# Two-layer graph attention on one core: layer 1's bound handed over in group 2, other order of the first turns and stores, two blocks scored by TensorE, the unread products taken out

## The chip, the cores and the metric

The kernel runs on one core of a Trainium2 chip. The metric is device time in microseconds (us) of one execution. The profiled execution is another one, taken by the hardware profiler; it took 519.26 us, of which the span from the first to the last instruction is 516.6 us.

## What is computed

Two attention layers over a graph of 4096 nodes with 128 features each, both with the same adjacency matrix (4096 x 4096 int32, few entries set). Cut to what matters:

```python
# layer 0
h = inlayer2 @ W.T + b
f1 = h @ w1 + b1;  f2 = h @ w2 + b2
coefs = softmax(leaky_relu(f1[:, None] + f2[None, :], 0.01) + mask(adj), axis=-1)
x = layernorm(x + coefs @ x)
# layer 1
h = x @ W
s1 = h @ a[:128];  s2 = h @ a[128:]
att = softmax(where(adj > 0, leaky_relu(s1[:, None] + s2[None, :], 0.2), -1e12), axis=1)
x = layernorm(x + elu(att @ h))
```

A row of the matrix without neighbours gets the mean of all rows. The kernel writes the exponent of a leaky ReLU of a sum as max(r[i], t[j]) times a factor of j, so that one weight is a maximum and a product with the mask byte.

## The kernel before

**Tiling.** The 4096 target rows are four groups of 1024 columns, and there are two layers: eight segments (`seg` 0 to 7). A segment walks over 32 source tiles (`jt` 0 to 31). For each tile VectorE makes a 128 x 1024 tile of weights (`make_weights`, L894; in segment 0 its first four tiles are made in two halves, `make_first`, L902), into a ring of four tiles, and TensorE multiplies it with the tile's values, two products of 512 columns each, which the profile shows as four matmuls of fp32 (`products`, L1227, and `first_products`, L1209, for the halves). TensorE's accumulators hold a whole segment.

**The mask.** The adjacency matrix comes in 64 chunks of 1 MB, each in two halves, into three slots (SP's queue, L346). A chunk's half is loaded when the mask of the chunk three before it has been made, since it takes its slot. ScalarE makes bytes of it (`make_mask_half`, L549, two per chunk), TensorE turns it (`turn_mask`, L1145, four matmuls), ScalarE stores it (`store_mask`, L561). Four source tiles of a segment need two chunks: tiles 0 to 3 the chunks 0 and 1, tiles 4 to 7 the chunks 2 and 3, and so on. In segment 0 the place of the turns among the products is written out by hand (`FIRST_TURNS`: after which tile which chunk is turned); later a chunk is turned after every second tile.

**The start.** The features of layer 0 (eight blocks of 512 rows) are loaded, then chunks 0 and 1, two blocks of x, and further chunks with three larger loads of x between them, all in SP's queue. VectorE scores blocks 2 to 7 with `u0_rows` (L800, 24 instructions). TensorE turns blocks 0 and 1 (L1129) and scores block 0 (L1135); GpSimd multiplies the four tiles of block 1 (L427) and ScalarE sums each of them (L567). The extremes of the scores go through TensorE (L1173, L1177, L1178) and give the layer's bound; from it come the factors (ScalarE L577, L578), the first half row of r (VectorE L829, ScalarE L582) and the second (turned scores L1170, copied by ScalarE L572, GpSimd L432, ScalarE L586). `keep_busy` issues products of 256 columns that nobody reads (L1151): two ahead of the first real work, one behind it, three behind `turn_mask(0)`.

**Values and the bound of layer 1.** VectorE makes the values of tiles 0 to 7 (L838), GpSimd those of tiles 8 to 31 (L439, 24 instructions). Behind them GpSimd sums x (L452, L456, L458, L460), which the mean needs, and then takes a square root with `pow` for layer 1's bound (L464, `bound1`). VectorE turns that into `bound_n[1]` and `bound_t[1]` in `part_bound1` (L876, L877), which stands in VectorE's order behind the weights of tile 27 of segment 0. The first reader is ScalarE's `make_factors(0)`, in the second half of segment 1's schedule. All engines run their instructions in the order of the program, and wait on semaphores.

```python
                if jt == 24:
                    keep_u1()
                if jt == 27:
                    part_bound1()
```

Of the kernel before, what the change touches and what calls it, by code (L numbers as in the profile page):

```python
# [6 lines left out]
def gat_resnorm_pair_kernel(  # L7
# [38 lines left out]
    P = 128  # L46
# [24 lines left out]
    with ctx:  # L71
# [76 lines left out]
        terms = small(28, 24)  # L148
        terms_pool = feat_t[:, 2 * BLOCK:3 * BLOCK]

# [60 lines left out]
        s1_rows_kept = sem("s1_rows_kept")  # L211
        pool_terms_made = sem("pool_terms_made")
        pool_scored = sem("pool_scored")
        second_r_args_made = sem("second_r_args_made")
# [63 lines left out]

        CONSTS = 5

        TURNED = (0, 1)
        BY_TENSOR = (0,)
        BY_VECTOR = (2, 3, 4, 5, 6, 7)
# [129 lines left out]
        def _(pool):  # L413
# [5 lines left out]
            G.memset(ones, 1.0).then_inc(const_ready, 1)  # L419
            G.memset(x_parts, 1.0).then_inc(const_ready, 1)  # L420
            G.memset(half_neg[:, :], -0.5).then_inc(const_ready, 1)
            G.memset(half_pos[:, :], 0.5).then_inc(const_ready, 1)

            pool.wait_ge(feat_loaded[1], 16)
            pool.wait_ge(u_rows_kept, 1)
            for t in range(K):
                G.tensor_tensor(terms_pool[:, t * D:(t + 1) * D], feat[:, K + t, :], u0_rows[:, P:2 * P], ALU.mult).then_inc(pool_terms_made, 1)  # L427

# [15 lines left out]
            for k in range(4):  # L444
                if k == 0:
                    pool.wait_ge(x_block_loaded[0], 16)
                    pool.wait_ge(x_block_loaded[1], 16)
                else:
                    pool.wait_ge(x_loaded[k - 1], 16)
                if k == 0:  # L450
                    pool.wait_ge(products_done, 1)
                    G.tensor_tensor(x_parts, lanes[:, 0], lanes[:, 1], ALU.add).then_inc(x_sum_step, 1)  # L452
                else:
                    for u in range(2):
                        pool.wait_ge(x_sum_step, 2 * k - 1 + u)
                        G.tensor_tensor(x_parts, x_parts, lanes[:, 2 * k + u], ALU.add).then_inc(x_sum_step, 1)  # L456
# [68 lines left out]
        def _(act):  # L525
# [10 lines left out]
            A.activation(u_pair[:, :], acc[1][0][:, 0:2], ACT.Copy).then_inc(u_kept, 1)  # L536
            for n in range(len(TURNED)):
                act.wait_ge(feat_turned, n + 1)
# [25 lines left out]
            A.activation(b_col[:, :], misc[0][:, P:P + 1], ACT.Copy).then_inc(b_col_kept, 1)  # L564
            for t in range(K):
                act.wait_ge(pool_terms_made, t + 1)
                ins = A.activation(terms_pool[:, t * D:(t + 1) * D], terms_pool[:, t * D:(t + 1) * D], ACT.Copy,  # L567
                                   accum_out=score0[:, K + t, 1:2])
            ins.then_inc(pool_scored, 1)
            make_mask(0)  # L570
            act.wait_ge(s1_rows_done, 2)
            A.activation(r_rows[:, 0, BLOCK:2 * BLOCK], acc[1][1][:, :], ACT.Copy).then_inc(s1_rows_kept, 1)  # L572
            make_mask_half(1, 0)
# [7 lines left out]
            half = r_rows[:, 0, 0:BLOCK]  # L581
            A.activation(half, half, ACT.Exp, scale=k0).then_inc(r_first_ready, 1)  # L582
            make_mask_half(1, 1)
            act.wait_ge(second_r_args_made, 1)
            half = r_rows[:, 0, BLOCK:2 * BLOCK]
            A.activation(half, half, ACT.Exp, scale=k0).then_inc(r_first_ready, 1)  # L586
            make_mask_half(2, 0)
            store_mask(1)
            make_mask_half(2, 1)
# [86 lines left out]

            for n in range(2, CHUNKS):
                store_mask(n)
# [106 lines left out]
        def _(dve):  # L785
# [20 lines left out]
            dve.wait_ge(score_kept, 2)  # L806
            dve.wait_ge(pool_scored, 1)
            V.tensor_scalar(negated, score0[:, :, 1], -1.0, None, ALU.mult).then_inc(negated_made, 1)
# [32 lines left out]
            def score_first(b):  # L841

                first = (b - BY_VECTOR[0]) * BLOCK
                scratch = terms_pool if b == 1 else terms[:, first:first + BLOCK]
                for t in range(K * b, K * b + K):
# [4 lines left out]
            def make_r_args():  # L850
                dve.wait_ge(s1_kept, len(BY_VECTOR) + 1)
                V.tensor_scalar(factor_r0, score0[:, :, 0], bound_r[:, 0:1], spread[:, 0:1],
                                ALU.add, ALU.min).then_inc(r_args_made, 1)
# [172 lines left out]
            for jt in range(TILES):  # L1026
# [4 lines left out]
                if jt == 4:  # L1031
                    keep_u0(0)
                    dve.wait_ge(u_rows_kept, 2)
                if jt in (5, 7, 9, 11, 13, 14, 15):
                    score_first({5: 1, 7: 2, 9: 3, 11: 4, 13: 5, 14: 6, 15: 7}[jt])
                if jt == 16:
# [3 lines left out]
                if jt == 24:  # L1040
                    keep_u1()
                if jt == 27:
                    part_bound1()
            for seg in range(1, GROUPS):
                for jt in range(TILES):
                    make_weights(seg, jt)
                    if seg == 1 and jt == 3:
                        keep_mean()
                    for b, (add_at, shift_at, score_at) in enumerate(((7, 10, 17), (13, 16, 23))):
                        e = 2 * seg - 2 + b  # L1050
# [68 lines left out]
        def _(pe):  # L1119
# [3 lines left out]
            def turn_features(n):  # L1123
                b = TURNED[n]
                pe.wait_ge(feat_loaded[b], 16)
# [21 lines left out]

            def keep_busy(count):

                for _ in range(count):  # L1150
                    mm(turned[1][:, 0:2 * P], ident[:, :], x_parts[:, 0:2 * P], start=True, stop=True)  # L1151

            pe.wait_ge(const_ready, CONSTS)
            keep_busy(2)
            pe.wait_ge(vec_loaded, 16 * 2)
            turn(misc[0][:, 2 * P:2 * P + 2], vec_rows, ident[0:2, 0:2]).then_inc(vec_turned, 1)
            keep_busy(1)
            pe.wait_ge(w0_loaded, 16)
# [5 lines left out]
            pe.wait_ge(u_kept, 1)  # L1164
            score_features(0)
            pe.wait_ge(biases_loaded, 16 * 3)
            mm(misc[0][:, P:P + 2], b0_row, ones[0:1, 0:2], start=True, stop=True).then_inc(b0_turned, 1)
            mm(acc[1][0][:, :], u_pair[:, 0:1].to_broadcast([P, P]), feat_t[:, 0:BLOCK], start=True, stop=True).then_inc(s1_rows_done, 1)
            pe.wait_ge(feat_t_kept, 2)
            mm(acc[1][1][:, :], u_pair[:, 0:1].to_broadcast([P, P]), feat_t[:, BLOCK:2 * BLOCK], start=True, stop=True).then_inc(s1_rows_done, 1)  # L1170
            pe.wait_ge(extremes_made, 1)
# [7 lines left out]
            turn_mask(0)  # L1179
            keep_busy(3)  # L1180

# [90 lines left out]
            for jt in range(K):  # L1272
                first_products(jt, 0)
                if jt == 1:
                    turn_mask(1)
            mm(misc[0][:, 0:P], w_cols[:, 0:1].to_broadcast([P, P]), w0_sb, start=True, stop=True).then_inc(u_rows_done, 1)

            FIRST_TURNS = {0: 2, 2: 3, 4: 4, 6: 5, 8: 6, 9: 7, 11: 8, 12: 9, 13: 10, 15: 11}
            for seg in range(LAST):
# [76 lines left out]
```

## Time and profile before

| | |
|---|---|
| time, median of 3 runs | 517.33 us (516.75 to 517.34) |
| profiled execution, its own time | 519.26 us |
| its span, mean granted clock of TensorE | 516.6 us, 0.987 |
| TensorE busy with matmuls | 496.7 us, 96% |
| VectorE busy | 426.0 us, 82% |
| ScalarE, GpSimd busy | 239.5 us, 132.6 us |
| HBM traffic | 165 GB/s over the span |

PE is TensorE, PEld its loads of the stationary operand, DVE VectorE, ACT ScalarE, POOL GpSimd, SP SyncE. A busy share is an average over stages that are bound by different things, so the stretches of a timeline count for more than this table. The matrix is loaded in the first half of the span only, with over 380 GB/s in the first tens of microseconds.

### The profile page before, as it was taken

How to read it: one execution, taken by the hardware profiler on the slowest of the kernel's cores; microseconds unless marked ns; L12 is line 12 of the kernel's file. 1: busy time of each engine (PE TensorE's matmuls, PEld its weight loads, DVE VectorE, ACT ScalarE, POOL GpSimd, SP SyncE). 2: the span in 40 equal slices, each digit the busy share in tenths (PEclk: the TensorE clock that was granted, in tenths of full speed). 3: DMA queues.
4: the chain of work that ended last, by engine and by line, in shares of the span. 5: the costliest groups of instructions: out<-in, count | busy, mean ns of one | idle time of the engine just before them, and what ended most of it. 6: DMA issues, size and time to landing. Idle time of an engine off the chain costs nothing.

```text
span 516.6 us, 5004 instructions
## 1 busy us (share of the span) xinstructions
PE 496.7 (96%) x1443; PEld 241.3 (47%) x1443; DVE 426.0 (82%) x862; ACT 239.5 (46%) x440; POOL 132.6 (26%) x111
## 2 busy tenths in 40 slices
PE   7989997999999999999999999999999999999991
PEld 4535543544545454454444444444444444444440
DVE  5789757799968998689987999799988999699434
ACT  4868654667766678667773232023102111023132
POOL 2199991013200041010400633012101130022111
PEclk9899998999999999999999999999999999999997
DMA  8999995888988799888731000101020011001100
GB/s 295 387 387 386 347 325 192 272 303 278 322 300 289 253 301 329 265 291 286 251 103 42 0 22 20 41 1 40 1 81 2 6 35 41 1 0 41 41 20 21
DMA packets 44136, 85.42 MB, mean 165 GB/s; under 512 B 3081, under 2 KB 3662, under 8 KB 44110
## 3 DMA queue, kind: packets, MB, share of 16 engines
q1 hardware_dynamic: 39664, 76.75, 44.0%
q10 hardware_dynamic: 4446, 8.36, 4.6%
q8 instruction: 11, 0.18, 0.1%
q14 instruction: 15, 0.12, 0.1%
HBM read 80.87 MB, written 4.23 MB: 165 GB/s over the span
## 4 chain that ended last, share of the span: by engine, by line
PE 83%; POOL 10%; DVE 2%; DMA 2%; issue 1%; ACT 1%; POOLq 0%; SPq 0%; DVEq 0%; ACTq 0%
PE acc L1227 76%; POOL values L439 7%; PE turned L1145 4%; POOL mask_t L456 2%; DMA mask_t<-in_x_dram 2%; PE misc L1258 1%; DVE mask_t L800 1%; PE misc L1246 1%; PE turned L1151 1%; POOL mask_t L452 0%; POOL adj_in L521 0%; DVE weights L894 0%; POOLq L71 0%; ACT mask L549 0%; DVE r_rows L829 0%
## 5 line engine op out<-in xcount | busy, mean ns | idle before, releaser
L1227 PE MATMUL acc<-weights,values 128*128 128x512 f32 x736 | 331.9, 595 | 4.7 <-DVE weights L894 4.7
L894 DVE SCALAR_TENSOR_TENSOR weights<-r_rows,factor_t,mask_t 128x1024 f32<-128x1024 f32 x184 | 235.6, 1311 | 37.3 <-PE acc L1227 33.7
L1227 PEld LDWEIGHTS acc<-weights,values 128*128 128x128 f32 x736 | 134.2, 191 | 147.6 <-issue 142.5
L549 ACT ACTIVATE mask<-adj_in 128x1024 fp8e4<-128x1024 int32 x128 | 128.1, 1048 | 2.0 <-DMA adj_in<-in_adj_dram 1.8
L1227 PE MATMUL acc<-mask_t,values 128*128 128x512 f32 x272 | 119.0, 592 | 0.0
L894 DVE SCALAR_TENSOR_TENSOR mask_t<-r_rows,factor_t,mask_t 128x1024 f32<-128x1024 f32 x68 | 88.5, 1349 | 4.3 <-PE acc L1227 4.3
L1227 PEld LDWEIGHTS acc<-mask_t,values 128*128 128x128 f32 x272 | 51.4, 190 | 63.1 <-issue 59.8
L470 POOL TENSOR_TENSOR rstd<-variance,half_neg 128x4 f32<-128x4 f32 x16 | 28.7, 1795 | 182.6 <-DVE variance L967 144.0
L561 ACT ACTIVATE mask_t<-turned 128x512 f32<-128x512 f32 x64 | 38.1, 596 | 74.1 <-PE turned L1145 71.7
L1145 PEld LDWEIGHTS turned<-ident,mask 128*128 128x128 f32 x256 | 31.9, 141 | 33.2 <-issue 32.7
L638 ACT ACTIVATE adj_in<-adj_in,shift_n,rstd 128x128 f32<-128x128 f32 x28 | 11.5, 482 | 74.3 <-DVE shift_n L971 74.3
L485 POOL TENSOR_TENSOR adj_in<-adj_in 128x512 f32<-128x512 f32 x7 | 13.5, 1928 | 112.8 <-ACT adj_in L750 112.8
L439 POOL TENSOR_SCALAR values<-mask_t,factor_b 128x127 f32<-128x127 f32 x24 | 37.6, 1580 | 9.3 <-DMA mask_t<-in_x_dram 9.3
L1145 PE MATMUL turned<-ident,mask 128*128 128x128 f32 x256 | 38.5, 273 | 0.0
L632 ACT ACTIVATE agg<-acc 128x512 f32<-128x512 f32 x15 | 8.9, 593 | 55.6 <-PE acc L1227 40.9
L480 POOL TENSOR_TENSOR x_sum<-x_sum,rows 128x128 f32<-128x128 f32 x31 | 25.1, 810 | 26.2 <-ACT rows L638 24.3
L980 DVE SCALAR_TENSOR_TENSOR agg<-rows,u_rows 128x128 f32<-128x128 f32 x64 | 20.3, 369 | 0.3
L638 ACT ACTIVATE rows<-rows,shift_n,rstd 128x128 f32<-128x128 f32 x32 | 13.1, 481 | 5.6 <-DVE shift_n L971 5.6
L750 ACT ACTIVATE adj_in<-adj_in,recip 128x128 f32<-128x128 f32 x28 | 8.9, 390 | 11.4 <-DVE recip L1009 11.4
L456 POOL TENSOR_TENSOR mask_t<-mask_t 128x512 f32<-128x512 f32 x6 | 10.3, 1724 | 0.7
L492 POOL TENSOR_TENSOR rows<-rows,adj_in 128x512 f32<-128x512 f32 x2 | 3.1, 1562 | 28.0 <-ACT adj_in L719 28.0
L995 DVE TENSOR_SCALAR empty<-misc 128x2 f32<-128x2 f32 x14 | 1.5, 150 | 10.4 <-PE misc L1258 10.4
(164 smaller groups left out, 234.0 us busy)
## 6 DMA issues: line engine op xcount, KB each, us to landing
adj_in<-in_adj_dram SPq DMA_DIRECT2D x128, 512.0 KB, 4.6
mask_t<-in_L_gnn_inlayer_dram SPq DMA_DIRECT2D x8, 256.0 KB, 4.8
r_rows<-r_dram ACTq DMA_DIRECT2D x4, 512.0 KB, 4.3
rows<-in_x_dram ACTq DMA_DIRECT2D x8, 256.0 KB, 4.0
x_dram<-rows ACTq DMA_DIRECT2D x8, 256.0 KB, 3.3
adj_in<-x_dram SPq DMA_DIRECT2D x8, 256.0 KB, 2.6
out_dram<-adj_in ACTq DMA_DIRECT2D x7, 256.0 KB, 2.0
mask_t<-in_x_dram SPq DMA_DIRECT2D x3, 512.0 KB, 8.8
```

Of the source, the lines that this page charges most:

```text
L439: G.tensor_scalar(values[:, t, 1:D], x_in[:, t, 1:D], x_in[:, t, 0:1], factor_b[0][:, t:t + 1], ALU.subtract, ALU.mult).then_inc(values_by ...
L456: G.tensor_tensor(x_parts, x_parts, lanes[:, 2 * k + u], ALU.add).then_inc(x_sum_step, 1)
L470: G.tensor_tensor(rstd[:, :], variance[:, :], half_neg[:, :], ALU.pow).then_inc(rstd_made, 1)
L480: G.tensor_tensor(x1_sum[:, :], x1_sum[:, :], rows[e % 2][:, s, :], ALU.add).then_inc(sum_added, 1)
L485: G.tensor_tensor(relu_pos[f % 2], relu_pos[f % 2], flat(rows1[f % 2][:, :, :]), ALU.add).then_inc(resid_added, 1)
L549: A.activation(mask[:, n % 2, h * 2 * BLOCK:(h + 1) * 2 * BLOCK], flat(adj_in[:, n % SLOTS, 2 * h:2 * h + 2, :]), ACT.Relu, scale=BIG, sat ...
L561: A.activation(mask_t[:, g, q, u * BLOCK:(u + 1) * BLOCK], turned[n % 2][:, :], ACT.Copy).then_inc(mask_stored, 1)
L638: ins = A.activation(tiles[:, s, :], tiles[:, s, :], ACT.Identity, bias=shift_n[:, s:s + 1], scale=rstd[:, s:s + 1])
L894: V.scalar_tensor_tensor(place_of(n), r_rows[:, seg % 2, :], factor_t[layer][:, jt:jt + 1], mask_bytes(g, q, k, 0, GROUP), ALU.max, ALU.mu ...
L980: ins = V.scalar_tensor_tensor(agg[:, s * D:(s + 1) * D], rows[e % 2][:, s, :], 1.0, u1_rows[:, k, :], ALU.mult, ALU.mult, accum_out=score ...
L1145: ins = turn(turned[n % 2][:, k * P:(k + 1) * P], words[:, k, :], ident[:, :])
L1227: ins = mm(acc[seg % 2][b][:, :], values[:, jt, :], place_of(n)[:, b * BLOCK:(b + 1) * BLOCK], start=jt == 0, stop=jt == TILES - 1)
```

## The change

- `part_bound1` moves from tile 27 of segment 0 to tile 5 of segment 1 (the second group).
- Block 1 is scored by TensorE like block 0; GpSimd's four products, ScalarE's four sums and VectorE's later four instructions on block 1 (L846 at tile 5) are gone. VectorE's other six blocks of `score_first` now come at tiles 5, 7, 9, 11, 13 and 15.
- The six unread products and the memset of `x_parts` are gone.
- The second half row's scores (L1170) come behind `turn_mask(0)`, and ScalarE's copy of them behind the first half's exponent; ScalarE's store of mask 1 and half of mask 2 come ahead of the second half's exponent.
- Turn 1 comes one tile earlier, turn 3 one tile earlier. ScalarE stores masks 2 and 3 before it makes masks 4 and 5.

```diff
-        CONSTS = 5
-        TURNED = (0, 1)
-        BY_TENSOR = (0,)
+        CONSTS = 4
+        BY_TENSOR = (0, 1)
...
-            G.memset(x_parts, 1.0).then_inc(const_ready, 1)
...
-            for t in range(K):
-                G.tensor_tensor(terms_pool[:, t * D:(t + 1) * D], feat[:, K + t, :], u0_rows[:, P:2 * P], ALU.mult).then_inc(pool_terms_made, 1)
...
                 if k == 0:
-                    pool.wait_ge(products_done, 1)
...
-            for t in range(K):
-                act.wait_ge(pool_terms_made, t + 1)
-                ins = A.activation(terms_pool[:, t * D:(t + 1) * D], terms_pool[:, t * D:(t + 1) * D], ACT.Copy,
-                                   accum_out=score0[:, K + t, 1:2])
-            ins.then_inc(pool_scored, 1)
             make_mask(0)
-            act.wait_ge(s1_rows_done, 2)
-            A.activation(r_rows[:, 0, BLOCK:2 * BLOCK], acc[1][1][:, :], ACT.Copy).then_inc(s1_rows_kept, 1)
             make_mask_half(1, 0)
...
             A.activation(half, half, ACT.Exp, scale=k0).then_inc(r_first_ready, 1)
+            act.wait_ge(s1_rows_done, 2)
+            A.activation(r_rows[:, 0, BLOCK:2 * BLOCK], acc[1][1][:, :], ACT.Copy).then_inc(s1_rows_kept, 1)
             make_mask_half(1, 1)
+            make_mask_half(2, 0)
+            store_mask(1)
             act.wait_ge(second_r_args_made, 1)
             half = r_rows[:, 0, BLOCK:2 * BLOCK]
             A.activation(half, half, ACT.Exp, scale=k0).then_inc(r_first_ready, 1)
-            make_mask_half(2, 0)
-            store_mask(1)
             make_mask_half(2, 1)
             make_mask(3)
...
-            for n in range(2, CHUNKS):
+            store_mask(2)
+            store_mask(3)
+            make_mask(4)
+            make_mask(5)
+            for n in range(4, CHUNKS):
...
-                if jt in (5, 7, 9, 11, 13, 14, 15):
-                    score_first({5: 1, 7: 2, 9: 3, 11: 4, 13: 5, 14: 6, 15: 7}[jt])
+                if jt in (5, 7, 9, 11, 13, 15):
+                    score_first(BY_VECTOR[(jt - 5) // 2])
...
-                if jt == 27:
-                    part_bound1()
...
+                    if seg == 1 and jt == 5:
+                        part_bound1()
...
             score_features(0)
+            score_features(1)
...
-            pe.wait_ge(feat_t_kept, 2)
-            mm(acc[1][1][:, :], u_pair[:, 0:1].to_broadcast([P, P]), feat_t[:, BLOCK:2 * BLOCK], start=True, stop=True).then_inc(s1_rows_done, 1)
...
             turn_mask(0)
-            keep_busy(3)
+            pe.wait_ge(feat_t_kept, 2)
+            mm(acc[1][1][:, :], u_pair[:, 0:1].to_broadcast([P, P]), feat_t[:, BLOCK:2 * BLOCK], start=True, stop=True).then_inc(s1_rows_done, 1)
...
                 first_products(jt, 0)
-                if jt == 1:
+                if jt == 0:
                     turn_mask(1)
...
-            FIRST_TURNS = {0: 2, 2: 3, 4: 4, 6: 5, 8: 6, 9: 7, 11: 8, 12: 9, 13: 10, 15: 11}
+            FIRST_TURNS = {0: 2, 1: 3, 4: 4, 6: 5, 8: 6, 9: 7, 11: 8, 12: 9, 13: 10, 15: 11}
```

## Rows read from the trace of the kernel before

**Rows 1.** The page: busy time, shares of the chain, costliest group.

```profile
PE 496.7 (96%) x1443; PEld 241.3 (47%) x1443; DVE 426.0 (82%) x862; ACT 239.5 (46%) x440; POOL 132.6 (26%) x111
...
PE 83%; POOL 10%; DVE 2%; DMA 2%; issue 1%; ACT 1%; POOLq 0%; SPq 0%; DVEq 0%; ACTq 0%
...
L1227 PE MATMUL acc<-weights,values 128*128 128x512 f32 x736 | 331.9, 595 | 4.7 <-DVE weights L894 4.7
```

**Rows 2.** The chain that ended last, in order of time: start us, us, what.

```profile
64.39 1.87 POOL mask_t L452
...
78.60 0.54 POOL bound L464
...
79.38 1.20 DVE weights L894
...
80.72 5.06 PE acc L1227 x8
...
86.21 3.44 PE acc L1227 x8
...
491.94 12.89 PE acc L1227 x30
```

**Rows 3.** Timeline of TensorE at 80.7 us [idle before, releaser].

```profile
80.72 5.06 PE L1227 MATMUL acc<-weights,values 128*128 128x512 f32 x8 [2.77 <-DVE weights L894]
```

**Rows 4.** Stretches: us, PE, PEld, DVE, ACT, POOL busy, PEclk, DMA share, GB/s.

```profile
12.00:15.20 3.20, 1.50 (x12) 1.40 (x13) 2.23 (x18) 2.88 (x6) 0.00 (x0) 1.00 1.06 384
15.30:18.60 3.30, 3.25 (x7) 1.87 (x7) 3.30 (x9) 3.14 (x6) 2.08 (x1) 0.50 1.05 384
18.70:27.00 8.30, 8.17 (x30) 4.06 (x28) 4.71 (x10) 6.77 (x9) 0.23 (x1) 1.00 1.05 387
...
80.70:83.50 2.80, 2.78 (x4) 1.25 (x5) 2.80 (x3) 0.00 (x0) 0.00 (x0) 0.50 0.97 322
83.50:90.00 6.50, 6.50 (x23) 3.29 (x22) 4.82 (x5) 2.49 (x3) 0.00 (x0) 1.00 0.21 61
```

**Rows 5.** Timeline of TensorE at the start.

```profile
6.16 1.95 PE L1129 MATMUL acc<-ident,mask_t 128*128 128x128 f32 x8
8.04 1.21 PE L1135 MATMUL acc<-u_pair,mask_t 128*128 128x2 f32 x8
...
17.80 2.38 PE L1209 MATMUL acc<-weights,values 128*128 128x512 f32 x4
...
25.41 0.60 PE L1145 MATMUL turned<-ident,mask 128*128 128x128 f32 x4
...
28.43 1.10 PE L1227 MATMUL acc<-weights,values 128*128 128x512 f32 x2 [1.56 <-DVE weights L894]
```

**Rows 6.** Timeline of ScalarE at the start.

```profile
12.37 1.06 ACT L549 ACTIVATE mask<-adj_in 128x1024 fp8e4<-128x1024 int32 x1 [0.29 <-DMA adj_in<-in_adj_dram]
...
14.95 0.33 ACT L577 ACTIVATE factor_b<-mask_t,bound_n 128x32 f32<-128x32 f32 x1
...
24.46 2.00 ACT L549 ACTIVATE mask<-adj_in 128x1024 fp8e4<-128x1024 int32 x2
26.36 0.59 ACT L561 ACTIVATE mask_t<-turned 128x512 f32<-128x512 f32 x1
27.97 1.06 ACT L549 ACTIVATE mask<-adj_in 128x1024 fp8e4<-128x1024 int32 x1 [1.02 <-DMA adj_in<-in_adj_dram]
```

**Rows 7.** Timeline of VectorE at the start.

```profile
6.66 0.54 DVE L800 SCALAR_TENSOR_TENSOR mask_t<-mask_t 128x128 f32<-128x128 f32 x1
...
8.73 0.28 DVE L800 SCALAR_TENSOR_TENSOR mask_t<-mask_t 128x128 f32<-128x128 f32 x1
...
26.98 1.30 DVE L894 SCALAR_TENSOR_TENSOR weights<-r_rows,factor_t,mask_t 128x1024 f32<-128x1024 f32 x1 [2.12 <-ACT mask_t L561]
```

**Rows 8.** Timeline of GpSimd.

```profile
6.57 1.87 POOL L427 TENSOR_TENSOR mask_t<-mask_t 128x128 f32<-128x128 f32 x4 [4.40 <-DVE mask_t L793]
...
26.77 33.63 POOL L439 TENSOR_SCALAR values<-mask_t,factor_b 128x127 f32<-128x127 f32 x21 [9.26 <-DMA mask_t<-in_x_dram]
```

More of the change, by code:

```diff
@@ L148, in gat_resnorm_pair_kernel @@
         terms = small(28, 24)
-        terms_pool = feat_t[:, 2 * BLOCK:3 * BLOCK]
         late = adj_in[:, :, :, :].rearrange("p s k c -> p (s k c)").bitcast(fp32)
@@ L211, in gat_resnorm_pair_kernel @@
         s1_rows_kept = sem("s1_rows_kept")
-        pool_terms_made = sem("pool_terms_made")
-        pool_scored = sem("pool_scored")
         second_r_args_made = sem("second_r_args_made")
@@ L419, in _ @@
             G.memset(ones, 1.0).then_inc(const_ready, 1)
-            G.memset(x_parts, 1.0).then_inc(const_ready, 1)
             G.memset(half_neg[:, :], -0.5).then_inc(const_ready, 1)
             G.memset(half_pos[:, :], 0.5).then_inc(const_ready, 1)
-            pool.wait_ge(feat_loaded[1], 16)
-            pool.wait_ge(u_rows_kept, 1)
-            for t in range(K):
-                G.tensor_tensor(terms_pool[:, t * D:(t + 1) * D], feat[:, K + t, :], u0_rows[:, P:2 * P], ALU.mult).then_inc(pool_terms_made, 1)
             pool.wait_ge(s1_rows_kept, 1)
@@ L536, in _ @@
             A.activation(u_pair[:, :], acc[1][0][:, 0:2], ACT.Copy).then_inc(u_kept, 1)
-            for n in range(len(TURNED)):
+            for n in range(len(BY_TENSOR)):
                 act.wait_ge(feat_turned, n + 1)
@@ L806, in _ @@
             dve.wait_ge(score_kept, 2)
-            dve.wait_ge(pool_scored, 1)
             V.tensor_scalar(negated, score0[:, :, 1], -1.0, None, ALU.mult).then_inc(negated_made, 1)
@@ L843, in score_first @@
                 first = (b - BY_VECTOR[0]) * BLOCK
-                scratch = terms_pool if b == 1 else terms[:, first:first + BLOCK]
+                scratch = terms[:, first:first + BLOCK]
                 for t in range(K * b, K * b + K):
@@ L850, in make_r_args @@
             def make_r_args():
-                dve.wait_ge(s1_kept, len(BY_VECTOR) + 1)
+                dve.wait_ge(s1_kept, len(BY_VECTOR))
                 V.tensor_scalar(factor_r0, score0[:, :, 0], bound_r[:, 0:1], spread[:, 0:1],
@@ L1123, in turn_features @@
             def turn_features(n):
-                b = TURNED[n]
+                b = BY_TENSOR[n]
                 pe.wait_ge(feat_loaded[b], 16)
@@ L1146, in turn_mask @@
                 ins.then_inc(mask_turned, 1)
-            def keep_busy(count):
-                for _ in range(count):
-                    mm(turned[1][:, 0:2 * P], ident[:, :], x_parts[:, 0:2 * P], start=True, stop=True)
             pe.wait_ge(const_ready, CONSTS)
-            keep_busy(2)
             pe.wait_ge(vec_loaded, 16 * 2)
             turn(misc[0][:, 2 * P:2 * P + 2], vec_rows, ident[0:2, 0:2]).then_inc(vec_turned, 1)
-            keep_busy(1)
             pe.wait_ge(w0_loaded, 16)
```

## The prediction, made before the changed kernel was run

> **What bounds the kernel now.** I read the page first: TensorE is busy for 496.7 of 516.6 us, and of the chain that ended last it holds 83%, GpSimd 10% [rows 1]. So TensorE sets the time, and something of GpSimd's does where it doesn't. The page also says that products waited 4.7 us in all for VectorE's weights.
>
> Then the chain in order of time [rows 2]. It runs through GpSimd's values (it waits 9.26 us for the first large load of x and starts at 26.77 us [rows 8]), through its sum of x from 64.39, to the `pow` of `bound1` at 78.60. VectorE's `part_bound1` follows, then a tile of weights (1.20 us), then the product at 80.72. From there to the end the chain is TensorE's alone: products and turns without a gap, down to the last products at 491.94. What is to be seen: the end of the kernel hangs on the moment at which TensorE resumes at 80.72, and that moment hangs on GpSimd and not on TensorE's own start.
>
> The timeline there [rows 3]: TensorE sat idle for 2.77 us. The eight matmuls behind it took 5.06 us, the next eight 3.44 us [rows 2], and the stretches [rows 4] say why: the granted clock was 0.50 from 80.7 to 83.5 us (1.2 GHz) and 1.00 (2.4 GHz) behind it. So the stall costs 2.77 + (5.06 - 3.44) = 2.77 + 1.62 = 4.39 us.
>
> Of the 4.7 us of idle, 1.56 us more stand ahead of tile 4's product at 28.43 [rows 5]; the 0.4 us left are of the same kind one step on (tile 8). VectorE made tile 4's weights at 26.98, after 2.12 us of waiting for ScalarE [rows 7]: mask 3 was turned at 25.41 [rows 5], and stored only at 26.36, since `make_mask(4)` (2.00 us from 24.46) stood ahead of the store [rows 6].
>
> **Part 1: `part_bound1` moved.** The two small VectorE instructions move behind the weights of tile 5 of segment 1, some ten tiles of 1.72 us and more later, at about 95 us; `bound1` is there at 79.2 us as before. Queued behind them in VectorE's order are tile 6's weights; nothing waits by then. Their only reader is `make_factors(0)`, late in segment 1. The stall of 2.77 us and the half clock behind it go: **-4.39 us**. What is late next? GpSimd's sum of x, ahead of the `pow`, is needed by TensorE behind tile 31. Before, that was at 80.72 + 5.06 + 0.44 + 3.44 = 89.7 us; now about 85.3 us, and the sum is ready at 78.6 us: 6.7 us of cover. VectorE needs 1.3 us for a tile of weights [rows 7], TensorE 1.72, so VectorE isn't the next bound.
>
> **Part 2: the scores of block 1 by TensorE.** GpSimd loses its four products (1.87 us [rows 8]). While they ran, four of VectorE's 24 score instructions took 0.54 us instead of 0.28 [rows 7]; that gives VectorE 4 x 0.26 = 1.0 us, and the extremes come 1.0 us earlier. TensorE gets eight more small matmuls (1.21 us for eight [rows 5]), before it has to wait for the extremes. But the gain is stopped at ScalarE. Its factors ran at 14.95 us, directly behind the mask of chunk 1's first half [rows 6], whose data lands one half (524 kB at 384 GB/s [rows 4], 1.37 us) behind the 12.37 us at which ScalarE got chunk 0's second half [rows 6]: 13.74 us, and the mask takes 1.06 us. The first block of x lands two halves and 262 kB later than 12.37, at about 15.8 us (estimated from the same rows), and VectorE's first values need it. So of 1.0 us I keep 0.2: the first products start at 17.6 instead of 17.80 us [rows 5]. Bounds: 0 and 0.4 us. The `score_first` of block 1 (four instructions of VectorE) is gone from a stretch where TensorE, not VectorE, is continuous: nothing.
>
> **Part 3: turns and stores.** TensorE's work from its first product to the end of turn 3 is now 12 matmuls of 512 columns at 0.43 us (3.44 / 8), three turns at about 0.44 and 0.2 us for a row of scores: 6.7 us at the full clock (before, turn 3 stood one tile later). Stored at once and not behind `make_mask(4)`, mask 3 would release tile 4's weights at 17.6 + 6.7 + 0.8 (turn's tail, store) = 25.1 us, against 26.98: 1.9 us of gain, at the full clock. ScalarE pays with masks 4 and 5, made behind the stores: up to 31.3 us instead of 30.4. Turn 4 comes behind tile 4's product at about 30.1 us and finds its mask at 29.3; turn 5 comes at 34 us. SP's loads of chunks 7 and 8, and the x load behind chunk 7, are issued up to 2 to 3 us later, behind some three chunks already queued (3 MB, 8 us at 384 GB/s): hidden. Without this cover turn 4 would stall TensorE by what mask 4 is late; there is 0.8 us of room.
>
> **Part 4: the unread products.** Now TensorE has nothing between the moved row of scores (done about 15 us) and the first product at 17.6 us. Before, unread products filled this stretch: with TensorE busy for 3.25 us of 15.3 to 18.6, at 0.50 of the clock, it had the full clock from 18.7 us on [rows 4]. Their lack takes away no work that anybody waits for, but it delays the clock's return. How much? The nearest row is the stall at 78 us: 2.77 us idle, then 2.8 us of products at half clock. The idle stretch here is alike (2.6 us) behind a stretch that was only half busy (1.50 of 3.2 us [rows 4]). I take 2.8 to 4.5 us at half clock behind 17.6 us, which costs half of that, 1.4 to 2.25 us; I use 1.8. Tile 4's weights then start at 25.1 + 1.8 = 26.9 us, 0.1 us before the old 26.98. Bounds: full clock throughout, -1.9 us; and half clock for 8 us, +2.1 us. The first three unread products lie ahead of real work that waits for loads; the eight turns of features were at half clock anyway (1.95 us for eight against 0.60 for a turn's four [rows 5]). If the half clock then lasts through the scores, the row of scores for the first half is late by up to 0.5 us, which the 1.0 us of part 2 covers.
>
> The Trainium skill, "TensorE: Matmul & The Clock Gate", Part 1, says that the throttled state is the default and that activity releases it, at a moment that falls differently from run to run. By this the clock's return behind 17.6 us would scatter, and executions at either bound, 511.0 and about 514.6 us, would occur beside the likeliest. The trace agrees as far as one execution can: half clock behind idle, full clock behind work.
>
> **From tile 4 to the stall** TensorE is continuous but for the 0.4 us at tile 8, which moves along (turn 5, store, weights). So what tile 4 gains or loses arrives at the end, since GpSimd no longer sets a fixed point. That also makes the new kernel's time depend on the start, as the old one's did not.
>
> **Sum.** Against the profiled execution: 519.26 - 4.39 - 0.1 = 514.8 us (span 516.6 to 512.1). The median of the runs was 517.33, 1.93 us under the profiled one; the same difference gives 512.8 us.
>
> **The rivals**, each as a median:
> - *Full clock at the start.* TensorE's extra scores and the moved row keep its clock up over the short idle time. For it: the row of scores now ends only 2.6 us before the first product. Against it: rows 4, where half-idle stretches ended at 0.50 both times. It gives 517.33 - 4.39 - 1.9 = 511.0 us.
> - *The clock comes back late.* 6 to 8 us at half clock, costing 1.1 to 2.1 us beyond full cover: about 514.2 us. For it: nothing is left to keep TensorE busy before 17.6 us. Against it: continuous work from then on, and 2.8 us sufficed at 83.5.
> - *The stall only changes its name.* Something of GpSimd's other than the bound holds TensorE at the same place, so the move does nothing: 517.3 us. For it, the sum of x is GpSimd's too; against it, 6.7 us of cover.
> - *Slower than before.* TensorE stays at half clock from its first product through tile 3. Its 6.7 + 4 x 0.43 = 8.4 us of work then take 16.9, and tile 4 starts at 34.5 instead of 28.43: +6.1 - 4.4 = +1.7, 519.0 us. It decides from about 12.6 us of half clock on (half of which, less the 1.9 us of part 3, is 4.4). Against it: no stretch of continuous products in the trace is at half clock for over 3.3 us.
>
> **How the numbers follow.** Likeliest case 0.60 (512.2 to 513.5), full clock at the start 0.18, late clock 0.14, stall renamed 0.05, slower 0.03. A change under 0.2% (about 1 us) can't be told from none here. Faster 0.92, same 0.05, slower 0.03. The range 510.8 to 514.6 us takes in the first three but the far end of the late clock.
>
> **What would show it.** In the changed kernel's profile: no gap ahead of the product behind tile 27, granted clock 1.00 there, products waiting for VectorE some 1.9 us in all instead of 4.7 [rows 1]; tile 4's product near 28.3 us; mask 3 stored directly behind its turn; factors still near 14.9 us; granted clock 0.50 for some 3 to 4 us behind 17.6. Wrong would be a new gap near tile 31 (sum of x), tile 4's product after 30.5 us, or turn 4 waiting for ScalarE.

## The result, and the profile after

| | before | after |
|---|---|---|
| median of 6 runs each, same chip | 517.04 us (516.59 to 518.67) | 514.30 us (513.93 to 514.73) |
| profiled execution: its time, span | 519.26, 516.6 us | 514.41, 512.6 us |

The ratio is 0.9943, 95% interval 0.9929 to 0.9958: 2.7 us faster, where 4.5 us were forecast (512.8 us; the range, 510.8 to 514.6, holds the result). From profile to profile the time fell by 4.85 us. So two things are to be explained: what the medians know that the first profile of before did not, and what the new start costs.

The page after; the lines answer to [rows 1] (in the changed kernel L1207 is the product, L881 a tile of weights, L1132 the turn, L889 a half tile of weights):

```profile
PE 495.1 (97%) x1439; PEld 241.1 (47%) x1439; DVE 428.5 (84%) x854; ACT 237.9 (46%) x432; POOL 135.3 (26%) x106
...
PE 95%; DVE 1%; POOL 1%; issue 1%; ACT 1%; DMA 1%; POOLq 0%; ACTq 0%; DVEq 0%
...
L1207 PE MATMUL acc<-weights,values 128*128 128x512 f32 x736 | 330.5, 593 | 0.8 <-DVE weights L881 0.8
```

TensorE now has 95% of the chain and GpSimd 1%; products wait 0.8 us for VectorE instead of 4.7. The place of the stall, TensorE's timeline in the changed kernel (answers to [rows 3]):

```profile
78.01 0.60 PE L1132 MATMUL turned<-ident,mask 128*128 128x128 f32 x4
78.45 3.60 PE L1207 MATMUL acc<-weights,values 128*128 128x512 f32 x8
```

No gap, and 3.60 us for eight matmuls: the product of tile 28 starts at 78.45 instead of 80.72 us. That is 2.3 us earlier, not 2.8, since the start is later. GpSimd's `pow` itself (answers to [rows 2], where it starts at 78.60 and takes 0.54):

```profile
80.14 1.55 POOL L453 TENSOR_TENSOR bound<-bound_sq,half_pos 128x1 f32<-128x1 f32 x1
```

It ends at 81.7 us, 2.6 us later than before, where the prediction said "as before". From the start of L458 (now L447) to the start of the `pow` GpSimd needed 1.22 us before, while VectorE stood still and waited for it, 7.13 us in all, and 2.95 us now, with VectorE making weights throughout (2.94 us in bound_alone, below). So the old wait had also sped up the chain that it waited for. It costs nothing here: `part_bound1` now runs at 91.26 us.

TensorE's timeline at the start (answers to [rows 5]; L1140 is the product with W, L1122 the scores, L1149 the first half's row):

```profile
4.96 0.80 PE L1140 MATMUL misc<-mask_t,w_cols 128*128 128x128 f32 x2 [1.36 <-DMA mask_t<-in_L_gnn_W_dram]
...
7.71 3.55 PE L1122 MATMUL acc<-u_pair,mask_t 128*128 128x2 f32 x16
...
11.70 2.08 PE L1149 MATMUL acc<-mask_t,u_pair 128*128 128x512 f32 x2
...
18.75 1.10 PE L1189 MATMUL acc<-weights,values 128*128 128x512 f32 x2 [0.38 <-DVE weights L889]
...
24.13 1.12 PE L1189 MATMUL acc<-weights,values 128*128 128x512 f32 x2 [0.67 <-DVE weights L889]
...
26.39 0.60 PE L1132 MATMUL turned<-ident,mask 128*128 128x128 f32 x4
...
29.09 1.96 PE L1207 MATMUL acc<-weights,values 128*128 128x512 f32 x4 [0.38 <-DVE weights L881]
```

The two matmuls of 512 columns at 11.70 take 2.08 us, the two at 18.75 only 1.10. The scores and the row behind them are slow too: busy_start below has 1.92 us for the same 16 score matmuls. So, by the durations, TensorE was at 1.2 GHz from the product with W until about 18 us, and at 2.4 GHz for the products. This is the reverse of what I forecast. Tile 4's product starts at 29.09 us (before: 28.43; forecast: 28.3). Who holds it: GpSimd, ScalarE and VectorE in the changed kernel (answers to [rows 6 to 8]):

```profile
19.11 3.52 POOL L422 TENSOR_SCALAR r_rows<-r_rows,bound_r,spread 128x512 f32<-128x512 f32 x1 [17.41 <-ACT r_rows L566]
```

```profile
15.68 0.32 ACT L559 ACTIVATE factor_b<-mask_t,bound_n 128x32 f32<-128x32 f32 x1 [0.87 <-DVE bound_t L808]
...
22.66 0.63 ACT L572 ACTIVATE r_rows<-r_rows 128x512 f32<-128x512 f32 x1 [1.28 <-POOL r_rows L422]
...
27.03 0.60 ACT L550 ACTIVATE mask_t<-turned 128x512 f32<-128x512 f32 x1 [0.42 <-PE turned L1132]
```

```profile
23.33 2.74 DVE L889 SCALAR_TENSOR_TENSOR weights<-r_rows,factor_t,mask_t 128x512 f32<-128x512 f32 x4 [2.48 <-ACT r_rows L572]
...
27.66 1.28 DVE L881 SCALAR_TENSOR_TENSOR weights<-r_rows,factor_t,mask_t 128x1024 f32<-128x1024 f32 x1 [0.82 <-ACT mask_t L550]
```

VectorE waits 2.48 us for the second half row, ScalarE 1.28 us for GpSimd, whose one step took 3.52 us. Products wait only 0.38 us at tile 4, where the forecast kept 1.56, but because the products ahead of it came later. Mask 3 is stored directly behind its turn, as the change means it.

### The profile page after: what moved, and what is told of

Its sections match the earlier page's. It is cut to its first block, busy times and chain, and to the rows that moved or that the text cites. A ratio compares the mean times of both kernels' runs of the same rounds, so it can differ in the third digit from the quotient of the medians.

```text
span 512.6 us, 4974 instructions
## 1 busy us (share of the span) xinstructions
PE 495.1 (97%) x1439; PEld 241.1 (47%) x1439; DVE 428.5 (84%) x854; ACT 237.9 (46%) x432; POOL 135.3 (26%) x106
## 4 chain that ended last, share of the span: by engine, by line
PE 95%; DVE 1%; POOL 1%; issue 1%; ACT 1%; DMA 1%; POOLq 0%; ACTq 0%; DVEq 0%
PE acc L1207 84%; PE turned L1132 5%; PE misc L1238 1%; POOL r_rows L422 1%; PE misc L1226 1%; PE acc L1122 1%; DMA mask_t<-in_L_gnn_W_dram 1%; DVE weights L881 1%; PE acc L1149 0%; PE acc L1189 0%; PE acc L1116 0%; PE acc L1160 0%; POOL adj_in L510 0%; ACT mask_t L550 0%; POOLq L71 0%
## 5 line engine op out<-in xcount | busy, mean ns | idle before, releaser
L1207 PE MATMUL acc<-weights,values 128*128 128x512 f32 x736 | 330.5, 593 | 0.8 <-DVE weights L881 0.8
L881 DVE SCALAR_TENSOR_TENSOR weights<-r_rows,factor_t,mask_t 128x1024 f32<-128x1024 f32 x184 | 239.6, 1336 | 35.3 <-PE acc L1207 33.1
L1207 PEld LDWEIGHTS acc<-weights,values 128*128 128x128 f32 x736 | 133.7, 190 | 142.6 <-issue 136.3
L1207 PE MATMUL acc<-mask_t,values 128*128 128x512 f32 x272 | 119.0, 592 | 0.0
L881 DVE SCALAR_TENSOR_TENSOR mask_t<-r_rows,factor_t,mask_t 128x1024 f32<-128x1024 f32 x68 | 88.5, 1351 | 4.2 <-PE acc L1207 4.2
L1207 PEld LDWEIGHTS acc<-mask_t,values 128*128 128x128 f32 x272 | 51.4, 190 | 63.1 <-issue 59.8
L1132 PEld LDWEIGHTS turned<-ident,mask 128*128 128x128 f32 x256 | 32.1, 142 | 33.7 <-issue 31.7
L1132 PE MATMUL turned<-ident,mask 128*128 128x128 f32 x256 | 39.0, 275 | 0.2 <-ACT mask L538 0.2
L445 POOL TENSOR_TENSOR mask_t<-mask_t 128x512 f32<-128x512 f32 x6 | 11.7, 1958 | 0.7
```

The source lines that it names most:

```text
L881: V.scalar_tensor_tensor(place_of(n), r_rows[:, seg % 2, :], factor_t[layer][:, jt:jt + 1], mask_bytes(g, q, k, 0, GROUP), ALU.max, ALU.mu ...
L1132: ins = turn(turned[n % 2][:, k * P:(k + 1) * P], words[:, k, :], ident[:, :])
L1207: ins = mm(acc[seg % 2][b][:, :], values[:, jt, :], place_of(n)[:, b * BLOCK:(b + 1) * BLOCK], start=jt == 0, stop=jt == TILES - 1)
```

## The experiments

Each kernel ran in five rounds beside the kernel before, on one of three chips: before_again, bound_alone, bound_back and busy_start on the first; after_again, second_by_vector, second_early and turns_as_before on the second; stall_filled and busy_start_and_vector on the third, with the single executions before_third and before_fourth. "Ratio" is to the kernel before on the same chip. "Rest" is the profile's span less the start of tile 4's product; it holds the stall and nothing of the start. "W" is the start of the first product with W.

| kernel | ratio to before (95%) | median | W | tile 4 | span | rest |
|---|---|---|---|---|---|---|
| before (first profile) | | 517.04 | 5.44 | 28.43 | 516.6 | 488.2 |
| after | 0.9943 (0.9929, 0.9958) | 514.30 | 4.96 | 29.09 | 512.6 | 483.5 |
| before_again | 1.0016 (1.0001, 1.0032) | 518.74 | 5.44 | 28.43 | 516.7 | 488.3 |
| bound_alone | 0.9953 (0.9937, 0.9969) | 515.37 | 5.44 | 29.22 | 513.4 | 484.2 |
| bound_back | 0.9970 (0.9959, 0.9982) | 516.39 | 4.35 | 28.48 | 514.1 | 485.6 |
| busy_start | 0.9937 (0.9919, 0.9956) | 515.01 | 5.44 | 27.68 | 511.2 | 483.5 |
| after_again | 0.9947 (0.9935, 0.9960) | 514.55 | 5.30 | 29.43 | 513.0 | 483.6 |
| second_by_vector | 0.9947 (0.9931, 0.9964) | 514.50 | 4.50 | 27.94 | 511.5 | 483.6 |
| second_early | 0.9982 (0.9970, 0.9995) | 516.58 | 4.58 | 30.24 | 513.8 | 483.6 |
| turns_as_before | 1.0017 (1.0004, 1.0031) | 518.25 | 6.14 | 34.32 | 518.0 | 483.7 |
| stall_filled | 0.9989 (0.9971, 1.0006) | 517.50 | 5.45 | 29.37 | 515.8 | 486.4 |
| busy_start_and_vector | 0.9903 (0.9866, 0.9940) | 513.25 | 5.43 | 29.55 | 513.1 | 483.6 |
| before_third, before_fourth | | 517.00, 517.30 (one each) | 5.44 | 28.22, 28.57 | 515.1, 515.4 | 486.9, 486.8 |

The last column is the firmest thing here: 483.5 to 483.7 us in seven profiles of six kernels without the stall that share the rest of the change, whatever their start did. From tile 4 on the new kernel is rigid, as forecast. The columns behind the median come from one execution each, and it isn't always a typical one: for busy_start and second_by_vector it was the fastest of six (513.02 and 513.27 us), for turns_as_before the slowest of eleven (520.10). What an edit is worth in time is therefore read from the ratio.

**before_again**: the kernel before, unchanged. The interval shows how far a kernel can stand from itself here: 1.0001 to 1.0032.

> The kernel before, unchanged, profiled once more. The profiled execution of before took 519.26 us, 2.2 us over the median of its runs, while that of the changed kernel lay on its median. Theory: the stall at tile 28 is a property of every execution, but what follows it differs: in some the granted clock falls to 0.50 behind it (1.6 us more), in some it stays at 1.00. Then this profile shows the same idle time of about 2.8 us ahead of tile 28's product, and either a span near 515 with the clock at 1.00 behind it, or 516.6 with 0.50. Rival: the difference lies outside the span, and span and clock repeat (516.6, 0.50 behind the stall).

Its profile repeats the first: span 516.7 us, idle 2.8 us at tile 28, eight matmuls behind it in 5.09 us. By itself it speaks for the rival; but before_third and before_fourth do not.

**bound_alone**: the move of `part_bound1` and nothing else.

```diff
-                if jt == 27:
-                    part_bound1()
...
+                    if seg == 1 and jt == 5:
+                        part_bound1()
```

> The kernel before with nothing changed but part_bound1 moved to tile 5 of segment 1. Theory A (the move gives all of the gain and the new start costs some 0.7 us of it): no gap ahead of tile 28's product, tile 4's product near 28.4 us, and 513.5 us, some 0.8 us below the changed kernel's 514.3. Theory B (start neutral in the median, as predicted): equal to the changed kernel, 514.3. If the stall costs 4.4 us in the median execution too: 512.6 us.

Measured 0.9953: 2.4 us of the 2.9 us that the whole change gives by the ratio. The chain of waits in this kernel runs through the place of the stall like this:

```profile
78.64 0.44 PE turned L1145 x4
79.08 3.44 PE acc L1227 x8
```

The gap is gone. Tile 4 came at 29.22 us, since in this execution the clock came down early enough to slow the bound's matmuls (L1177 0.58 us, before 0.38) and the turn behind them (1.12, before 0.66). With the stall in place such a delay is without effect: in stall_filled (below) tile 4 came at 29.37 us, and GpSimd's `pow` still at 78.59. Now it counts. Theories A and B of this run can't be told apart: the intervals of bound_alone and of the changed kernel overlap.

**bound_back**: the changed kernel with the bound at its old place (the diff above, reversed).

> The changed kernel with part_bound1 put back behind tile 27 of segment 0. The end then hangs again on GpSimd's chain and not on the start: the gap ahead of tile 28 returns, 2 us or more, and the time is 517 us within 1 us, the same as before although the start differs. Rival: the rest of the change removes the stall by itself (other order, less work on VectorE): 514.3 us.

Measured 0.9970. Tile 28 in this kernel, TensorE's timeline:

```profile
77.40 0.60 PE L1132 MATMUL turned<-ident,mask 128*128 128x128 f32 x4
79.86 3.67 PE L1207 MATMUL acc<-weights,values 128*128 128x512 f32 x8 [1.87 <-DVE weights L881]
```

The stall is back, 1.87 us long, and the clock stays at 2.4 GHz behind it (3.67 us for eight). GpSimd's `pow` started at 77.70 us, 0.9 us earlier than in before, and that is what the stall is shorter by. The rest is 2.1 us over the rigid 483.5. The change's other parts don't remove the stall. So the stall's length depends on GpSimd's chain, and its worst part, the fall of the clock, need not come.

**stall_filled**: before, with TensorE kept at work across the stall.

```diff
+                    if seg == 0 and jt == 27:
+                        pe.wait_ge(mask_stored, 17)
+                        for _ in range(3):
+                            mm(turned[0][:, :], ident[:, :], flat(values[:, 0:K, :]), start=True, stop=True)
```

> The kernel before, with three unread products of 512 columns (2.6 us at full clock) behind the turn after tile 27, where TensorE otherwise sits idle for GpSimd's bound; nothing else is changed, so the product of tile 28 still waits for VectorE until 80.7 us. It takes away the fall of the clock behind the stall and leaves the stall. Profile: clock 1.00 through 80 to 84 us, tile 28's eight matmuls in 3.5 us instead of 5.06, span 515.0. Theory A (the clock fell behind the stall in nearly every execution, as in both profiles): median 1.6 us (0.3%) under before. Theory B (it falls in some executions only, and the profiled ones were such): median within 0.6 us of before.

Measured 0.9989, interval 0.9971 to 1.0006: nearer to theory B. TensorE's timeline in it:

```profile
78.72 2.74 PE L1293 MATMUL turned<-values,ident 128*128 128x512 f32 x6
...
81.29 3.60 PE L1227 MATMUL acc<-weights,values 128*128 128x512 f32 x8
```

The filling ended at about 81.3 us, 0.6 us behind the weights, so it cost a little itself; with that counted, theory A would still have asked for 1 us (0.2%) of gain in the median. The interval holds that too, so the median alone doesn't decide. The spans of all runs speak for B. Of the 62 executions of before that ran beside the other kernels, 46 have a span of 514.4 to 515.7 us and 16 one of 516.0 to 518.4; of the twelve of before_again, four lie at 515.2 to 515.4 and eight at 516.5 to 518.3. The profiles with the fall (516.6 and 516.7) belong to the upper group, which is the smaller one over all; the median execution belongs to the lower. (Why before_again's twelve fall mostly into the upper one stays open; its ratio of 1.0016 comes of it.) The twelve of stall_filled lie at 515.0 to 516.3: none reaches 516.5. That every execution of the upper group had the fall isn't shown. Two more profiles show what the lower group looks like:

**before_third, before_fourth**: the kernel before, one execution each.

> The kernel before once more, for the start of its third profile: in two profiles the clock fell behind the stall. If this third one shows 0.50 behind it and a span of 516.6 as well, the fall is the rule; if it stays at 1.00 the span is 515.0.

> The kernel before a fourth time, for the same question: 516.6 us of span with the clock at 0.50 behind the stall, or 515.0 with 1.00.

TensorE's timeline and the stretch behind the stall in before_third (columns as in [rows 4]):

```profile
80.52 3.67 PE L1227 MATMUL acc<-weights,values 128*128 128x512 f32 x8 [2.78 <-DVE weights L894]
```

```profile
80.70:83.50 2.80, 2.80 (x7) 1.22 (x7) 2.80 (x3) 0.00 (x0) 0.00 (x0) 1.00 0.94 339
```

The same 2.78 us of idle time, and the clock stays at 1.00; before_fourth has 2.77 and 3.67. The spans are 515.1 and 515.4 us, some 1.4 us under the first two. So behind the same gap the clock fell in two profiles of four, and the two without it, at 517.00 and 517.30 us, lie at the median.

**after_again** is the changed kernel once more, the base of second_by_vector, second_early and turns_as_before.

> The changed kernel once more, on the chip of the three runs beside it. It serves as their base. Expected ratio to before 0.994, as measured; in the profile no gap at tile 28. If the clock's phase varies from execution to execution, tile 4's product may move between 27.5 and 30 us, and the span moves with it by the same amount, since nothing but TensorE stands between tile 4 and the end; if the end still hung on GpSimd, the span would stay at 512.6 whatever tile 4 does.

Tile 4 moved by 0.34 us with the landing of W (4.96 to 5.30 us), and the span by 0.4.

**busy_start**: the changed kernel with the first three unread products back: two ahead of the first real work and one behind it (and with them the memset of `x_parts` and the wait of GpSimd's sum).

```diff
+            keep_busy(2)
             pe.wait_ge(vec_loaded, 16 * 2)
             turn(misc[0][:, 2 * P:2 * P + 2], vec_rows, ident[0:2, 0:2]).then_inc(vec_turned, 1)
+            keep_busy(1)
```

> The changed kernel with the three unread products ahead of and behind the first real work put back (the memset of x_parts and the wait of GpSimd's sum with them), the three behind turn_mask(0) left out. Theory: TensorE was at half clock from 5 to 18.6 us in the changed kernel for want of them (16 score matmuls in 3.55 us, the score rows in 2.08 instead of 1.12), so the bound came 1.1 us later and with it the second half row of r. With them the 16 score matmuls take about 2 us, factors start near 14.9 us, VectorE's second halves near 22 instead of 23.3 us, and the time is 513.5 us. Rival: the start is bound by loads and by GpSimd's 3.5 us, so 514.3 us.

```profile
7.59 1.92 PE L1124 MATMUL acc<-u_pair,mask_t 128*128 128x2 f32 x16 [0.34 <-ACT mask_t L530]
...
9.80 2.08 PE L1158 MATMUL acc<-mask_t,u_pair 128*128 128x512 f32 x2
...
27.68 1.96 PE L1216 MATMUL acc<-weights,values 128*128 128x512 f32 x4 [0.38 <-DVE weights L883]
```

The 16 scores take 1.92 instead of 3.55 us, and tile 4 comes 1.4 us earlier in this profile, the fastest of its six executions. But the clock fell again at the end of the scores (2.08 us for the row). By the median the ratio is 0.9937 against 0.9943 and 0.9947: a gain of some 0.4 us that the intervals don't separate from none.

**second_by_vector**: the second half row's arguments on VectorE, from PSUM; GpSimd's step and ScalarE's copy gone.

```diff
+                    if h == 0 and jt == 1:
+                        dve.wait_ge(s1_rows_done, 2)
+                        V.tensor_scalar(r_rows[:, 0, BLOCK:2 * BLOCK], acc[1][1][:, :], bound_r[:, 0:1], spread[:, 0:1],
+                                        ALU.add, ALU.min).then_inc(second_r_args_made, 1)
```

> The changed kernel, with the second half row's arguments made by VectorE straight from the accumulator, behind the second tile's first half; ScalarE's copy and GpSimd's 3.52 us step are gone. Theory: in the changed kernel GpSimd's step (19.1 to 22.6 us) holds the second half's exponent and VectorE's second halves (23.3 us); with a step of 0.8 us on VectorE the second halves start near 22 us and the time falls by about 1 us below the changed kernel. Rival: the masks (chunk 3 lands near 21.7 us, its turn waits for ScalarE) bind at once, gain under 0.3 us.

```profile
18.97 0.80 DVE L1009 TENSOR_SCALAR r_rows<-acc,bound_r,spread 128x512 f32<-128x512 f32 x1
...
21.64 2.74 DVE L883 SCALAR_TENSOR_TENSOR weights<-r_rows,factor_t,mask_t 128x512 f32<-128x512 f32 x4 [0.54 <-ACT r_rows L566]
```

In the profile, the fastest of its six executions, VectorE's second halves start 1.7 us earlier than in the changed kernel's first profile and tile 4 1.15 us earlier, of which 0.46 us is the earlier landing of W. The medians are equal (0.9947 both): alone, it isn't shown to pay.

**second_early**: the second row's scores and their copy where they were.

```diff
+            pe.wait_ge(feat_t_kept, 2)
+            mm(acc[1][1][:, :], u_pair[:, 0:1].to_broadcast([P, P]), feat_t[:, BLOCK:2 * BLOCK], start=True, stop=True).then_inc(s1_rows_done, 1)
             pe.wait_ge(extremes_made, 1)
```

> The changed kernel with the second half row's scores and their copy at their places of before (ahead of the extremes and of chunk 1's mask). GpSimd then starts on it as soon as the bound is there, some 3 us earlier. If the late second row costs the start, the second halves start near 22 us and the time is 0.5 to 1 us lower than the changed kernel's. Against it: the row's 1.7 us at half clock stand ahead of the extremes, so factors and first products come up to 1.7 us later: 514.3 or more.

```profile
13.19 1.92 PE L1151 MATMUL acc<-mask_t,u_pair 128*128 128x512 f32 x2
14.89 0.42 PE L1154 MATMUL misc<-ident,extremes 128*2 128x128 f32 x1
```

The row at half clock stands ahead of the extremes, as its second theory said: 2.0 us slower than the changed kernel beside it. GpSimd's step took 2.08 us here and ended at 19.35, 3.3 us earlier than in the changed kernel; but VectorE's second halves began at 23.73 us all the same, since ScalarE first waited 2.08 us for turn 1, which stood behind late products. So the move of the row is a gain, under this clock, though it delays the row.

**turns_as_before**: the old order of turns and stores in the changed kernel.

```diff
-                if jt == 0:
+                if jt == 1:
                     turn_mask(1)
-            FIRST_TURNS = {0: 2, 1: 3, 4: 4, ...
+            FIRST_TURNS = {0: 2, 2: 3, 4: 4, ...
```

(with it ScalarE's stores of masks 1 to 3 at their old places)

> The changed kernel with the order of turns 1 and 3 and of ScalarE's stores as before (mask 3 stored behind make_mask(4); mask 1 behind the second exponent). As predicted in part 3, the new order is worth up to 1.9 us at tile 4: then this is 1 to 1.9 us slower than the changed kernel. Rival: the second halves of the weights, held by GpSimd, bind as late as the turns: within 0.5 us.

ScalarE and TensorE in this kernel:

```profile
23.85 0.63 ACT L570 ACTIVATE r_rows<-r_rows 128x512 f32<-128x512 f32 x1 [2.72 <-POOL r_rows L422]
24.39 1.04 ACT L538 ACTIVATE mask<-adj_in 128x1024 fp8e4<-128x1024 int32 x1
25.33 0.58 ACT L550 ACTIVATE mask_t<-turned 128x512 f32<-128x512 f32 x1
```

```profile
34.32 1.96 PE L1203 MATMUL acc<-weights,values 128*128 128x512 f32 x4 [1.24 <-DVE weights L877]
```

518.25 against 514.55 us: 3.7 us slower, and with 1.0017 no faster than before (before_again stands at 1.0016), though the stall at tile 28 is gone. ScalarE's store of mask 1 stands behind an exponent that waits 2.72 us for GpSimd. In this profile, the slowest of eleven, TensorE also started on W 0.8 us later than in after_again.

**busy_start_and_vector**: busy_start and second_by_vector together.

> The changed kernel with both edits that helped its start in the profiles: the three unread products ahead of the first scores, and the second half row's arguments made by VectorE. The start chain (product of W, scores, bound, second halves) is then shorter by both: tile 4's product near 27.3 us (29.1 in the changed kernel), span near 510.9, time 0.7 to 1.5 us under the changed kernel, ratio to before 0.992. Rival: from tile 4 on the masks' landings bind (chunk 3 lands near 21.7 us at the earliest), and it equals the better of the two alone, ratio 0.994.

Measured 0.9903 (0.9866 to 0.9940), the lowest ratio. The stretch of 8 to 12 us of its profile, and tile 4:

```profile
8.00:12.00 4.00, 3.89 (x19) 2.28 (x18) 3.97 (x39) 1.23 (x2) 0.00 (x0) 0.72 1.04 372
```

```profile
29.55 1.95 PE L1214 MATMUL acc<-weights,values 128*128 128x512 f32 x4 [0.45 <-DVE weights L877]
```

In the profiled execution the clock fell at about 9.8 us and was low into the first products (six of them took 4.33 us), so its tile 4 is late and its time, 514.88 us, lies at the upper end of its runs (512.1 to 515.0). Its interval and the changed kernel's overlap by a little, and they ran on different chips: that it beats before is shown, that it beats the changed kernel is likely only.

## Why the prediction was right and where it was not

**The stall (part 1): mechanism right, one term too large.** TensorE hung on GpSimd's bound, and moving its reader takes the gap away: bound_alone shows it alone, bound_back shows it return. The cover behind it held, though smaller than forecast: the sum of x was ready at 80.2 us instead of 78.6, and TensorE used it at 86.2 without a wait. `bound1` wasn't there "at 79.2 us as before" but at 81.7. The term "(5.06 - 3.44) = 1.62" is the one that was mis-sized: it is there in two profiles of before out of four, and not in the median. What an execution without the fall gives is the gap, 2.78 us, and 0.23 us for the first matmuls (3.67 against 3.44): 3.0 us in all. The forecast's conversion by "the same difference" of 1.93 us carried the error on: the first profile was 2.2 us over its median because of this fall and of 0.9 us more outside the span (2.66 us; 1.77 to 1.90 in the other three), and the changed kernel's profile was on its median.

**The scores by TensorE (part 2).** I let VectorE's 1.0 us be stopped by ScalarE at 14.95 and kept 0.2 us. In fact the bound came later: ScalarE's factors ran at 15.68, waiting 0.87 us for VectorE. The step that failed is "If the half clock then lasts through the scores, the row of scores for the first half is late by up to 0.5 us": it lasted through twice as many scores (3.55 us instead of 1.21 for half of them) and through the row (2.08 instead of 1.12). TensorE reached the extremes at 13.56 instead of 13.20 us although VectorE had them 1.2 us earlier (11.90 instead of 13.14; 0.5 us of that is the earlier start on W).

**The turns and stores (part 3): too small.** I had 1.9 us; the runs show 3.7 us in this kernel. What the working left out is the second half row. I costed its move at nothing. ScalarE's copy of it came at 18.41 us, GpSimd's step took 3.52 us, beginning among VectorE's half tiles of weights (2.08 before), and the exponent came at 22.66 instead of 17.61 us. In the old order the stores would have queued behind it; the new order lets them pass. So a good part of part 3's gain pays for a delay that the same change makes; how much is argued from these lines, since no run has both the row and the turns at their old places in the changed kernel. Tile 4 came 0.66 us later instead of 0.1 us earlier.

**The unread products (part 4): the half clock was in another place.** I expected half clock behind 17.6 us. The half clock lay ahead of it, in the chain to the bound. busy_start's profile points to the three at the very start (scores in 1.92 instead of 3.55 us), but no gain in the median is shown for them alone.

**Together.** Before_third against after, turn by turn: from turn 5 to turn 17, just ahead of tile 28, the changed kernel is 0.88 us behind (turn 17 at 78.01 instead of 77.13 us); from turn 18 to the last product it is 2.14 us ahead (turn 18 at 81.89 instead of 84.02). So the start cost 0.9 us and the stall was worth 3.0. (Against the first profile of before the same reading gives 0.66 and 4.39 us, the latter the forecast's own number.) Another 0.3 us comes at the very end, in VectorE's last layer norm, which neither the prediction nor the change speaks of. Before, and after:

```profile
511.05 0.16 DVE L959 TENSOR_TENSOR mean_gap<-stats 128x4 f32<-128x4 f32 x1
511.44 0.17 DVE L960 TENSOR_TENSOR squares<-stats 128x4 f32<-128x4 f32 x1 [0.23 <-issue]
```

```profile
507.32 0.17 DVE L946 TENSOR_TENSOR mean_gap<-stats 128x4 f32<-128x4 f32 x1
507.40 0.16 DVE L947 TENSOR_TENSOR squares<-stats 128x4 f32<-128x4 f32 x1
```

The second instruction starts 0.39 us behind the first, or 0.08. The long step is in all six profiles of kernels built on before (bound_alone and stall_filled too) and in none of the eight built on the changed kernel; what makes it stays open. The sum is 2.14 + 0.31 = 2.45, and the spans differ by 2.5 us (515.1 and 512.6). The medians differ by 2.7.

**What was luck.** The time of the likeliest case (512.2 to 513.5 us) did not come. The measured 514.30 us lies beside the 514.2 of "the clock comes back late", but that case did not happen either: TensorE had its full clock at the first product. The range held because its upper part had been drawn for that late clock; it took in 1.4 us less of gain from the stall and 0.8 us more of cost at the start, less 0.3 us at the end that nobody had forecast. And within the start two misses cancel in part: the delay of the second half row, and a gain from the turns and stores of 3.7 us instead of 1.9.

Why the clock falls behind one gap of 2.8 us and not behind another stays open: the profiles of before differ in nothing else that the records show at that place. The Trainium skill, "TensorE: Matmul & The Clock Gate", Part 1, describes a monitor that runs freely of the kernel; the traces agree with that in so far as the same gap was followed by either clock.

## What to carry to other kernels

A wait that hangs on a side engine hides every delay ahead of it. Take it away, and the start, the landing of the first load and the clock at the start go straight into the time; cost those again before you count the whole stall as gain. Take the price of a clock fall from several profiles, not from one. And where a step is moved later, follow what queues behind its reader on each engine: here the order of the stores was worth 3.7 us, in part, it seems, because another move had made it necessary. An engine that waits can also speed up the one it waits for: take the wait away, and the chain behind it is slower than the trace of before says.

## What the runs showed of the hardware that was not expected

- TensorE was busy without a gap with 16 score matmuls, and its clock neither rose in the changed kernel (3.55 us for them, and half clock on to about 18 us) nor held in busy_start (1.92 us for them at full clock, then 2.08 us for two matmuls that take 1.12).
- The granted clock's column reads 1.00 in the changed kernel up to 18 us, while the durations show half of it (2.08 us against 1.10 for two matmuls of 512 columns). Here the durations were the better witness.
- A first load of 64 KB, issued at 1.53 to 1.57 us, let TensorE start on W anywhere from 4.35 to 6.14 us in six profiles. With unread products ahead of it the start was 5.43 to 5.45 in eight.
- GpSimd's 128 x 512 step took 2.08 us in before, although VectorE was busy for all of it (mostly with `tensor_scalar`), and 3.52 us in the changed kernel, where it began among VectorE's half tiles of weights (`scalar_tensor_tensor`) and VectorE stood still for its second half. A busy share alone doesn't tell which it will be.
- The same chain of small GpSimd steps took 1.22 us from start to start while VectorE stood still, and 2.95 us while it made weights.
